# Seven block products in place of eight in five of sixteen gate/up passes of a macaron block on eight cores

### What is the reference?

```python
def _weight_quant(w):
    scale = 1.0 / jnp.clip(jnp.mean(jnp.abs(w)), 1e-05)
    return jnp.clip(jnp.round(w * scale), -1.0, 1.0) / scale       # -1, 0 or 1, times one number
def _act_quant(x):
    scale = 127.0 / jnp.clip(jnp.max(jnp.abs(x), axis=-1, keepdims=True), 1e-05)
    return jnp.clip(jnp.round(x * scale), -128.0, 127.0) / scale   # whole numbers, times one per row
def _bitlinear(x, w):
    return jnp.einsum('bsi,oi->bso', _act_quant(x), _weight_quant(w))
def _L0_ffn_ref(x, w_gate, w_up, w_down):                          # w_gate, w_up 4096 x 1024
    gate = jax.nn.silu(_bitlinear(x, w_gate))
    up = _bitlinear(x, w_up)
    return _bitlinear(gate * up, w_down)
...
x = x + 0.5 * _L0_ffn_ref(_layernorm(x), w_gate, w_up, w_down)     # first half
x = x + _L0_attn_ref(_layernorm(x), w, u, mix_k, mix_v, mix_r, Wk, Wv, Wr, Wo)   # WKV recurrence over time
x = x + 0.5 * _L0_ffn_ref(_layernorm(x), w_gate, w_up, w_down)     # second half
```

### What does the change do?

Five gate/up passes, those of the second half of tiles 2, 3, 4, 5 and 7, are computed by Winograd's form of Strassen's scheme. Two token groups become the rows of a 2 x 2 block matrix and the two halves of the 1024 channels its columns; the weights of two blocks of 512 inner columns are the other 2 x 2 block matrix. The product needs seven block products instead of eight, of 4 matmuls each, for gate and for up. Four of the seven use differences of weight blocks, four use sums of activation blocks, all of them whole numbers. The differences are formed in place in the ring during gate/up of the first half of tile 3, the gate's by GpSimd and the up's by VectorE, and stored to `scr_t`. The activation sums are formed by VectorE. Sums of the products are in part formed by accumulating into the same bank; ScalarE copies one bank to another once and holds three products in SBUF, VectorE forms one sum for each of gate and up, GpSimd another. A pass loads 28 units of 512 KB where it loaded 16. Layouts of `xqT` and `hqT` now keep a token group's columns together. The first half of every tile and the second half of tiles 0, 1 and 6 keep eight products.

```diff
+    ORD = (1, 5, 2, 6, 3, 7, 4)
+    NP = len(ORD)
+    LEFT = {5: 0, 6: 1, 7: 2, 3: 3}
+    NIP = NIW // 2
+    NG = 2 * NIP
+    HK = NCT // 2
+    S2, S3, S5 = 0, 1, 2
+    BX, BY, BZ = ((0, 1), (2, 3)), (4, 5), (6, 7)
+    T0 = 3
+    SEVEN = {(1, t) for t in range(T0 - 1, NT) if t != NT - 2}
+    VSTEP = {4: 0, 5: 6, 6: 13, 7: 19, 8: 28}
+    ASTEP = {4: 1, 5: 3, 6: 4, 7: 6, 8: 7}
...
+        held = hqT.bitcast(F32)
+        lsum = [lrp[0].bitcast(F16), v_sb]
...
+        def combinations(r0, r1):
+            b11, b21 = ap2(r0, 0, UB // 2), ap2(r0, UB // 2, UB // 2)
+            b12, b22 = ap2(r1, 0, UB // 2), ap2(r1, UB // 2, UB // 2)
+            return ((b11, b12, b11), (b12, b22, b12), (b22, b22, b11), (b21, b21, b22))
...
+        def spare_at(u):
+            return freed_at[("gu0", T0, u[2] | 3)] + 4 if combined(u) else freed_at[u]
...
-                e.dma_start(ring[slot(n)][:], unit_src(ph, k)).then_inc(w_in[slot(n)].tick(n, 16), 16)
+                if before(n) >= 0 and combined(units[before(n)]):
+                    m = units[before(n)][2]
+                    e.wait_ge(comb_st[m].sem, comb_st[m].val("all"))
+                if (ph, t) == ("sg1", T0 - 1) and ORD[k % NP] >= 4:
+                    m = 4 * (k // NP) + (2 if ORD[k % NP] in (6, 7) else 0)
+                    for i in (m, m + 1):
+                        e.wait_ge(comb_st[i].sem, comb_st[i].val("all"))
+                to = ap3(ring[slot(n)], 0, 2, UB // 4, UB // 4) if ph in ("sg0", "sg1") else ring[slot(n)][:]
+                e.dma_start(to, unit_src(ph, k)).then_inc(w_in[slot(n)].tick(n, 16), 16)
...
+            def combine_gates():
+                for w in range(NIP):
+                    n0, n1 = [unit_no[("gu0", T0, 4 * w + i)] for i in (0, 2)]
+                    r0, r1 = ring8[slot(n0)], ring8[slot(n1)]
+                    e.wait_ge(pe.sem, pe.val(("unit", n1)))
+                    for dst, a, b in combinations(r0, r1):
+                        e.tensor_tensor(dst, a, b, ALU.subtract, saturate=False).then_inc(po.tick(), 1)
+                        own()
+                    for i, n in ((0, n0), (2, n1)):
+                        e.dma_start(scr_t[2 * w + i // 2, :, :], ring[slot(n)][:]
+                                    ).then_inc(comb_st[4 * w + i].tick("all", 16), 16)
+                    e.wait_ge(dv.sem, dv.val(("combined", w)))
+                    for i in (1, 3):
+                        n = unit_no[("gu0", T0, 4 * w + i)]
+                        e.dma_start(scr_t[8 + 2 * w + i // 2, :, :], ring[slot(n)][:]
+                                    ).then_inc(comb_st[4 * w + i].tick("all", 16), 16)
+            def third(f, t, i):
+                for j in range(2):
+                    e.wait_ge(ac.sem, ac.val(("held", f, t, i, 7, j)))
+                    if i:
+                        e.wait_ge(dv.sem, dv.val(("h", f, t, i - 1, 22)))
+                    elif j == 0:
+                        e.wait_ge(dv.sem, dv.val(gate_2_read_before(f, t)))
+                    e.tensor_tensor(held_at(1, S3) if j else gate[2][:], held_at(j, S3), held_at(j, S5), ALU.add
+                                    ).then_inc(po.tick(("c22", f, t, i, j)), 1)
...
+            def seven(f, t, free, wkv_at):
+                sc = gsc[f]
+                def first_copied(i):
+                    for j in range(2):
+                        e.wait_ge(pe.sem, pe.val(("p", f, t, i, 1, j)))
+                        if i == 0:
+                            e.wait_ge(dv.sem, free)
+                        elif j == 0:
+                            e.wait_ge(ac.sem, ac.val(("gate", f, t, i - 1, 11)))
+                        else:
+                            e.wait_ge(dv.sem, dv.val(("h", f, t, i - 1, 11)))
+                        e.activation(psum(BY[j], IW), psum(BX[i % 2][j], IW), ACT.Copy
+                                     ).then_inc(ac.tick(("copied", f, t, i, j)), 1)
+                def hold(i, p, bank, kind):
+                    for j in range(2):
+                        e.wait_ge(pe.sem, pe.val(("p", f, t, i, p, j)))
+                        if i and kind == S2:
+                            e.wait_ge(dv.sem, dv.val(("h", f, t, i - 1, 12) if j else ("c12", f, t, i - 1, 0)))
+                        if i and kind != S2:
+                            e.wait_ge(po.sem, po.val(("c22", f, t, i - 1, j)))
+                        if i and kind == S3 and j:
+                            e.wait_ge(dv.sem, dv.val(("h", f, t, i - 1, 22)))
+                        e.activation(held_at(j, kind), psum(bank[j], IW), ACT.Copy
+                                     ).then_inc(ac.tick(("held", f, t, i, p, j)), 1)
...
+                first_copied(0)
+                for i in range(NG):
+                    slot_here = next((s for s, at in wkv_at.items() if at == i), None)
+                    if i:
+                        silu_21(i - 1)
+                    hold(i, 5, BZ, S5)
+                    if i:
+                        silu_22(i - 1)
+                    silu_11(i)
+                    hold(i, 6, BX[i % 2], S2)
+                    if slot_here is not None:
+                        wkv_exponentials(t - 1, slot_here)
+                    hold(i, 7, BX[i % 2], S3)
+                    if slot_here is not None:
+                        wkv_sigmoid(t - 1, slot_here)
+                        if i + 1 < NG:
+                            first_copied(i + 1)
+                        silu_12(i)
+                    else:
+                        silu_12(i)
+                        if i + 1 < NG:
+                            first_copied(i + 1)
+                silu_22(NG - 1)
+                silu_21(NG - 1)
...
+            def left_sums(f, t):
+                for sub in range(NSUB):
+                    e.wait_ge(xqT_in[sub].sem, xqT_in[sub].val((f, t)))
+                if f == 0:
+                    e.wait_ge(pe.sem, pe.val(("kvr", t - 1, 2, NCT - 1)))
+                own()
+                for pair in range(2):
+                    a11, a12, a21, a22 = [ap2(xqT, 2 * pair * C + i * (C // 2), C // 2) for i in range(4)]
+                    s1, s2, s3, s4 = [ap2(lsum[f], (2 * i + pair) * (C // 2), C // 2) for i in range(4)]
+                    e.tensor_tensor(s1, a21, a22, ALU.add).then_inc(dv.tick(), 1)
+                    e.tensor_tensor(s3, a11, a21, ALU.subtract).then_inc(dv.tick(), 1)
+                    own()
+                    e.tensor_tensor(s2, s1, a11, ALU.subtract).then_inc(dv.tick(), 1)
+                    own()
+                    e.tensor_tensor(s4, a12, s2, ALU.subtract).then_inc(dv.tick(("left", f, t, pair)), 1)
+            def combine_ups():
+                step = 0
+                for w in range(NIP):
+                    while step <= 2 * NSUB * (w + 1):
+                        yield
+                        step += 1
+                    n0, n1 = [unit_no[("gu0", T0, 4 * w + i)] for i in (1, 3)]
+                    e.wait_ge(pe.sem, pe.val(("unit", n1)))
+                    for dst, a, b in combinations(ring8[slot(n0)], ring8[slot(n1)]):
+                        own()
+                        e.tensor_tensor(dst, a, b, ALU.subtract, saturate=False
+                                        ).then_inc(dv.tick(("combined", w)), 1)
+                        yield
...
+            def seven(f, t, bg, pace):
...
+                def second(i):
+                    for j in range(2):
+                        e.wait_ge(pe.sem, pe.val(("p", f, t, i, 3, j)))
+                        e.wait_ge(ac.sem, ac.val(("held", f, t, i, 6, j)))
+                        e.tensor_tensor(held_at(1, S2) if j else gate[1][:], psum(BZ[j], IW),
+                                        held_at(j, S2), ALU.add).then_inc(dv.tick(("c12", f, t, i, j)), 1)
+                for i in range(NG):
+                    if i:
+                        h_21(i - 1)
+                        more()
+                        h_22(i - 1)
+                        h_max(i - 1, 2 * ((i - 1) % 2) + 1)
+                        if i == NG - 1:
+                            quant_h(f, t, 1, NIP)
+                    more()
+                    h_11(i)
+                    more()
+                    second(i)
+                    more()
+                    h_12(i)
+                    h_max(i, 2 * (i % 2))
+                    if i >= NG - 2:
+                        quant_h(f, t, 2 * (i % 2), NIP)
+                h_22(NG - 1)
+                h_21(NG - 1)
+                h_max(NG - 1, 3)
+                quant_h(f, t, 3, NIP)
+                turned_before.append((f, t))
...
                 if r == NT - 1:
                     break
+                left_sums(1, r - 1)
+                e.wait_ge(x_ld.sem, x_ld.val(("d1", r)))
                 down_out(0, r)
                 own()
-                gu(1, r - 1, ln_attn(r), 3)
...
+            def seven(f, t):
+                ph = f"sg{f}"
+                def product(i, p):
+                    w, pair = i // 2, i % 2
```

(198 more changed lines are left out.)

69 lines of the change are left out of this document (48 added, 21 removed).

### Where does the old version spend its time?

The page is one execution under the profiler, slowest core; times in us unless marked ns, Lnnn a source line. Parts: engine busy times, 40 slices in busy tenths (PEclk is TensorE's granted clock), DMA queues, the critical chain, the costliest instruction groups (busy, mean ns, idle before and its releaser), DMA issues.

```text
span 3444.4 us, 42368 instructions; the slowest of 8 cores (3426.2 to 3444.4 us)
## 1 busy us (share of the span) xinstructions
PE 3147.5 (91%) x14342; PEld 1410.2 (41%) x14342; DVE 2184.2 (63%) x3123; ACT 1034.7 (30%) x1211; POOL 646.9 (19%) x581
## 2 busy tenths in 40 slices
PE   0377799989899899999999999999999999999898
PEld 0132344434344344444444444444444444444343
DVE  7554357877827954566774678566775677658633
ACT  3553113516404601013430235012430245136110
POOL 0001312513302600000420034000420033005200
PEclk9699999999999999999999999999999999999999
DMA  9876987274276253746365453747355463653533
GB/s 301 282 224 157 296 255 195 98 202 128 62 214 214 62 147 132 192 121 186 128 160 171 131 175 123 179 127 196 124 142 185 129 185 117 172 177 116 128 117 80
DMA packets 479027, 562.21 MB, mean 163 GB/s; under 512 B 376032, under 2 KB 376032, under 8 KB 473696
## 3 DMA queue, kind: packets, MB, share of 16 engines
q1 hardware_dynamic: 469888, 509.16, 51.1%
q0 software_dynamic: 4608, 25.17, 2.4%
q10 hardware_dynamic: 4320, 25.17, 2.2%
HBM read 397.96 MB, written 69.21 MB: 136 GB/s over the span
## 4 chain that ended last, share of the span: by engine, by line
PE 76%; DVE 9%; DMA 4%; issue 4%; ACT 3%; POOL 1%; SPq 1%; ACTq 0%; DVEq 0%; another core or an unknown queue 0%; POOLq 0%
PE psA L1342 40%; PE psA L1393 24%; PE psA L1426 10%; PE psA L1443 3%; DMA atf<-Watt 2%; DVE hbuf L1113 2%; ACT q8a L676 1%; DMA scr_f<-q8a 1%; DVE chS L837 1%; ACT q8b L676 1%; SPq L340 1%; DMA hqT<-hbuf 1%; DVE hbuf L1095 1%; DVE qb L1028 1%; DVE red L814 1%
## 5 line engine op out<-in xcount | busy, mean ns | idle before, releaser
L1342 PE MATMUL psA<-ring,xqT 128*128 128x512 fp8e4 x8192 | 1804.2, 383 | 112.7 <-ACT gate L693 44.3
L1342 PEld LDWEIGHTS psA<-ring,xqT 128*128 128x128 f16 x8192 | 805.2, 99 | 1107.9 <-issue 166.2
L1393 PE MATMUL psA<-ring,hqT 128*128 128x512 fp8e4 x4096 | 893.1, 381 | 20.1 <-DVE hs L1093 13.0
L693 ACT ACTIVATE gate<-psA,gsc 128x512 f32<-128x512 f32 x512 | 342.4, 686 | 1424.9 <-PE psA L1342 1298.7
L1113 DVE SCALAR_TENSOR_TENSOR hbuf<-psA,usc,gate 128x512 f16<-128x512 f32 x512 | 378.9, 745 | 483.9 <-PE psA L1342 328.8
L1393 PEld LDWEIGHTS psA<-ring,hqT 128*128 128x128 f16 x4096 | 401.8, 98 | 509.4 <-issue 30.9
L1426 PE MATMUL psA<-lrp,ring 128*128 128x512 bf16 x1536 | 332.8, 379 | 0.0
L563 POOL TENSOR_SCALAR ve<-mv 128x4 f32<-128x4 f32 x24 | 17.0, 707 | 1495.6 <-DVE mv L870 1495.5
L1141 DVE SCALAR_TENSOR_TENSOR xs<-psA,dsc,xs 128x1024 f32<-128x1024 f32 x60 | 76.3, 1282 | 304.9 <-PE psA L1393 175.6
L1119 DVE TENSOR_REDUCE hm<-hbuf 128x1 f32<-128x1024 f16 x192 | 234.1, 1219 | 20.5 <-DVE hbuf L1113 0.9
L1426 PEld LDWEIGHTS psA<-lrp,ring 128*128 128x128 bf16 x1536 | 150.3, 98 | 181.2
(11 more groups left out here) (118 smaller groups left out, 2186.7 us busy)
## 6 DMA issues: line engine op xcount, KB each, us to landing
ring<-scr_f SPq DMA_DIRECT2D x379, 512.0 KB, 4.5
ring<-scr_a SPq DMA_DIRECT2D x128, 512.0 KB, 4.6
xs<-x SPq DMA_DIRECT2D x15, 2048.0 KB, 9.1
chS<-Wffn SPq DMA_DIRECT2D x14, 2048.0 KB, 31.9
scr_x<-xs SPq DMA_DIRECT2D x14, 2048.0 KB, 10.8
xs<-scr_x SPq DMA_DIRECT2D x13, 2048.0 KB, 9.1
atf<-Watt POOLq DMA_DIRECT2D x16, 1024.0 KB, 17.7
out<-xs SPq DMA_DIRECT2D x7, 2048.0 KB, 10.8
```

Source lines behind the costliest of these rows:

```text
L693: e.activation(gate[n % 4][:], psum(2 * (n % 4), IW), ACT.Silu, scale=sc[:, sub:sub + 1]).then_inc(ac.tick(("gate", f, t, n)), 1)
L1342: mm = e.matmul(psum(b, IW), ap2(xqT, ct * TT + sub * P, P), bass.AP(ring8[s], ct * IW, [[UB, P], [1, IW]]), start=(ct == 0), stop=(ct == ...
L1393: mm = e.matmul(psum(2 * sub + cw, 512), ap2(hqT, (k * NJ + j) * TT + sub * P, P), bass.AP(ring8[s], j * C + cw * 512, [[UB, P], [1, 512]] ...
```

### How fast was the old version?

| | us |
|---|---|
| median of 3 runs (lowest, highest) | 3449.94 (3441.93, 3787.42) |
| span of the profiled execution on its slowest core | 3444.4 |
| spans of the eight cores in it | 3426.2 to 3444.4 |
| TensorE matmul busy | 3147.5 (91%) |
| VectorE busy | 2184.2 (63%) |
| ScalarE busy | 1034.7 (30%) |
| GpSimd busy | 646.9 (19%) |
| mean granted TensorE clock of the eight cores | 0.972 to 0.975 |

### What happened to the run time?

New time over old: 1.0092, so slower.

The changed kernel took 3479.18 us (median of 4 runs, 3474.04 to 3775.78); the kernel before 3451.36 us. The ratio is 1.0092, 95% interval 1.0064 to 1.0120: slower by 0.9%, where 1.5% faster was forecast. In some executions, of either kernel, the cores of a die ran at a lower clock and took longer; they raise some medians here, and the ratios leave them out.

The account below looks back on a forecast made before the run. TensorE was taken to bound the kernel where the change acts: 3450 us less 69 us of matmuls plus 17.5 us (7.5 for passes, 4 last tile, 6 tile 3) gave about 3398 us, between 3378 and 3435.

Parts of the forecast that it names:

- What bounds the kernel: Gate/up passes: TensorE is the bound; one matmul in eight less in five passes saves 69.4 us, all on the path.
- the forecast of 12.1: Changed gate/up passes: a group of 56 matmuls on TensorE lasts 12.1 us.
- ScalarE kept up: Each group of 56 matmuls: four SiLUs and eight copies at 0.597 us take ScalarE 7.5 us, if no table change is needed.
- I give each pass 1.5 us for its start, its end and such waits: Five changed passes: start, end and waits for banks held by a long VectorE operation cost +7.5 us in all.
- VectorE's idle time over whole passes: VectorE idled 351 us ahead of the twelve passes' multiplications, said to be more than its added operations take.
- a single long operation can now hold a bank up: Changed passes: a caveat to VectorE's spare time, covered only within the 1.5 us given each pass.
- +6 us forecast: Tile 3: the differences hold ring buffers, so loads get late at times, +6 us.
- GpSimd's time: Tile 3: GpSimd's 16 differences, at four times 1.27 us, take 81 us of a pass of 111 us.
- the rival that had been named: Tile 3: GpSimd needs over twice its time, the ring runs dry, bank waits use up the gain: 3455 us; no separate chance.
- +4 us forecast for the activation sums: Last tile: sums stand between transposed input and pass, and hold back the down pass's banks, +4 us.

### Why was the prediction wrong?

The main cause of the slowdown is where two pieces of VectorE's work stood: ahead of the operations that free PSUM banks, so that TensorE waited for those banks and ran its next matmuls at the lower clock. The first are the mixes (blends of each token with the one before it, input of the next projections), the second is a quantization of hidden rows at the end of a pass. With the mixes, the same work, spread over the pass the kernel took 3448.9 us in place of 3479.2; with the last multiplications also put ahead of that quantization 3430.1, 0.7% faster than the kernel before. The second cause is that GpSimd's weight differences block VectorE's operations: with them cut to 64 columns besides, the kernel took 3417.6. Together these are 62 of the 99 us by which the changed kernel stayed above the kernel before less its saved matmuls.

- **What bounds the kernel: held for TensorE's own pace.** 69.4 us of matmuls were taken off five passes. A group of 56 matmuls lasted 12.08 us, as the forecast of 12.1, wherever nothing held it up. ScalarE kept up, with 597 ns a copy and no table load between copy and SiLU.
- **The step that failed: "I give each pass 1.5 us for its start, its end and such waits".** From the down pass before to the down pass behind, the stretch around the second half's pass of tile 3 should have gone from 207.2 to 193.4 us, and took 210.8: 17.4 us lost. Of them 6.0 us were two waits in the last two groups for VectorE's sums, 4.5 us waits in the projections behind (4.1 of them for a bank that VectorE had not freed), 1.6 us a wait at the start, and the rest mostly matmuls at the lower clock behind the waits. The same stretches of tiles 2, 4 and 5 lost 19.2, 18.6 and 19.9 us: 75 us in the four, where 6 had been forecast. I had compared VectorE's idle time over whole passes with its added work. But the mixes came in steps of up to 4.2 us, eight operations in a row, and between the third product of a group and the next use of its bank there are 24 matmuls, 5.2 us. I had named this ("a single long operation can now hold a bank up") and not priced it. Spread out, with VectorE as busy (148.1 us in the stretch, 149.8 where they stood together), the mixes cost TensorE nothing inside the pass: 30.3 us came back over four passes.
- **The end of a pass.** The quantization of the third token group, about 3.5 us, stood ahead of the two multiplications that free banks. Before the change the projections never waited (their group had 0.0 us of idle time). Reordered, the wait fell from 4.07 to 0.42 us a pass and 18.8 us came back by the medians, 24 by the ratios to the kernel before timed beside each.
- **Tile 3: +6 us forecast, 18.3 us measured, by another mechanism.** The stretch is the first half's gate/up with the output projection behind it up to its last 52 matmuls: 134.8 us, where it took 116.5. The ring did not run dry, TensorE waited for no weights, and GpSimd's time was rather over-estimated: 70.9 us for 81. So the rival that had been named, slow differences that let the ring run dry, did not come either. But VectorE's differences took up to 5.6 us in place of 2.29, and its quantization 4.30 in place of 1.29, while GpSimd ran. With GpSimd's differences cut to 64 columns the stretch came down to 120.1 us and the kernel to 3465.2 us. With VectorE's own cut instead it came down to 124.6 us, which was given back in the next pass: x landed late, TensorE waited 8.8 us, and the kernel took 3478.0 us.
- **The last tile: +4 us forecast for the activation sums.** From the last piece of its output projection to the end the kernel took 209.0 us (3271.09 to 3480.1) where it took 220.3 (3224.13 to 3444.4): 11.3 us of 13.8 saved, so 2.5 us lost. The size is near by luck: no wait in the trace is for the activation sums. The pass waited 0.71 us at its start, for sums into x, and 4.09 us at its end for the last multiplication, as the others did. It is the one pass of seven products with no mixes and no layer norm beside it on VectorE, and no wait lies inside it, which agrees with the cause.
- **The account.** 3450 less 69.4 is 3380.6 us; the kernel took 98.6 us more. 30.3 is the place of the mixes, 18.8 the order at the end, about 12.5 GpSimd's blocking (3430.1 less the 3417.6 without it). No run took the 37 us left apart, but the trace of the kernel with all three taken away shows where they lie. The four passes with their projections still lose 4 to 8 us each, 24 in all. About 12 of these are waits at their starts, up to 3.6 us long, for VectorE's sums into x, and there VectorE itself had waited 4.2 to 6.6 us for the load of x; some 5 are waits of about 1.2 us for SiLU at their ends. The output projection of tile 3 and the down pass behind it lose some 10 us, and the last tile 3 us.

### What carries over to other kernels?

Before matmuls are removed from a pass, list for each bank the operations of the other engine that stand between its last matmul and its release, longest first, and compare that with the time until the bank's next turn. VectorE busy for 83% of a pass cost TensorE no wait inside it (81.1 of 97.8 us, mixes spread), and at 78% steps of 4 us in the wrong place did. Put operations that free banks ahead of those that only feed a later stage. Elementwise work moved to GpSimd is paid for on VectorE, where here it delayed operations with two SBUF inputs, or `TENSOR_SCALAR` on 16-bit data, by up to 3.3 us, nearly the length of one of GpSimd's, so keep it away from stretches in which VectorE is the one waited for.

### What did the runs show of the hardware?

- VectorE's operations with two SBUF inputs, or `TENSOR_SCALAR` on 16-bit SBUF data, waited until GpSimd's operation in flight had ended: 2.29 us became 4.3 to 5.6, 1.29 became 4.30, 1.23 became 4.53, and one of 64 columns took 2.84 us in place of 0.23. Beside the same GpSimd operations the multiplication from PSUM (0.74 us) and the maximum over one SBUF input (1.22 us) kept their length. The multiplication with a held product, two SBUF inputs, became 1.61 us beside a GpSimd sum. The Trainium skill, GPSIMD Engine Reference, section 8, Key points, says that GpSimd contends with VectorE's instructions "in a 2-port perf mode or with two SBUF inputs". The trace agrees in which operations are hit, with these numbers.
- It went both ways. A difference of VectorE's that began 0.14 us before GpSimd's (1373.17 and 1373.31 us) kept its 2.29 us, and GpSimd's took 5.84 us, where most of its 16 took 3.82 to 3.84.
- Short waits cost twice. After a wait of 4.92 us eight matmuls took 3.57 us in place of 1.89, at a granted clock of 0.50; behind the wait of 4.07 us, 168 matmuls took 37.8 us, and 36.4 once it was gone.
